# A graph network with experts on one core: 40 slots for the gathers of the convolutions, taken twenty at a time, and 24 slots for the message rows

### Which function is being tuned?

```python
x = x + segment_sum(edge_weight[:, None] * layernorm(x)[src], dst)      # weighted message sum
x = x + moe(layernorm(x))                                               # 8 experts, top 2
h = layernorm(x)
h = relu(gcn_conv(h, src, dst, W1, b1))                                 # convolution 1
h = layer_norm(gcn_conv(h, src, dst, W2, b2), gamma, beta)              # convolution 2
x = x + h
x = x + ffn_on_the_better_half(layernorm(x))
# gcn_conv: m = segment_sum((x * deg_out**-0.5 @ W)[src], dst); m * deg_in**-0.5 + b
```

### What does the change do?

Deeper rings, and one wait for twenty gathers.

The message stage uses 24 slots in place of 16, with one semaphore for four slots. The convolutions get a ring of their own of 40 slots (28 in the work buffer, 12 behind the first three tables), with one semaphore for each half. Gather i waits for the product of item i - 40, and the product waits for its gather only at the first item of each half, there for all twenty gathers of it.

```diff
-        WORK = 4900
+        WORK = 7200
+    UM, UC = 24, 40
+        GR = [work[:, 0:28 * (D + 1)].rearrange("p (u w) -> p u w", w=D + 1),
+              tables[:, 3 * NIP:3 * NIP + 12 * (D + 1)].rearrange("p (u w) -> p u w", w=D + 1)]
+        GC = [g_[:, u, :] for g_ in GR for u in range(g_.shape[1])]
...
             def gathers(tag, table):
                 for i in range(NI):
-                    u = i % U
-                    if i >= U:
-                        pool.wait_ge(z(f"{tag}_mm"), i + 1 - U)
-                    g.indirect_dma_start(G[:, u, 0:D], None, table,
+                    u = i % UC
+                    if i >= UC:
+                        pool.wait_ge(z(f"{tag}_mm"), i + 1 - UC)
+                    g.indirect_dma_start(GC[u][:, 0:D], None, table,
                                          bass.IndirectOffsetOnAxis(ap=SRCI[:, i:i + 1], axis=0)
-                                         ).then_inc(z(f"ring_dma{u}"), 16)
+                                         ).then_inc(z(f"conv_in{u // 20}"), 16)
...
             def item_products(tag):
                 for i in range(NI):
-                    u = i % U
+                    u = i % UC
                     pe.wait_ge(z(f"{tag}_oh"), i + 1)
-                    pe.wait_ge(z(f"ring_dma{u}"), 16 * (i // U + 1) + BEFORE[tag])
+                    if u % 20 == 0:
+                        pe.wait_ge(z(f"conv_in{u // 20}"), 320 * (i // UC + 1) + BEFORE[tag])
                     if i >= 8:
                         pe.wait_ge(z(f"{tag}_add"), i - 7)
-                    pe.matmul(ps[i % 8][:, 0:D + 1], OHP[:, i % (2 * OHN), :], G[:, u, 0:D + 1], start=True, stop=True
+                    pe.matmul(ps[i % 8][:, 0:D + 1], OHP[:, i % (2 * OHN), :], GC[u], start=True, stop=True
                               ).then_inc(z(f"{tag}_mm"), 1)
...
             for i in range(NI):                      # ScalarE, message stage
-                u = i % U
+                u = i % UM
                 act.wait_ge(z("m_mm"), i + 1)
-                if i >= U:
-                    act.wait_ge(z(f"ring_dma{u}"), 16 * (i // U))
+                if i >= UM and i % 4 == 0:
+                    act.wait_ge(z(f"ring_dma{u // 4}"), 64 * (i // UM))
                 a.activation(G[:, u, 0:D], ps[i % 3][:, 0:D], ACT.Copy, scale=WT[:, i:i + 1]).then_inc(z("m_row"), 1)
```

More of the change, by code:

```diff
@@ L71, in gnn_program @@
     NB8 = NI // 8
+    assert UM % 8 == 0 and NI % 8 == 0 and NI % UC == 0
     W = D + 2
@@ L183, in gnn_program @@
         OHP = ta[:, 0:2 * OHN * P].rearrange("p (s n) -> p s n", n=P)
-        G, BOH8 = carve(0, U * W, 2 * 222)
+        G, BOH8 = carve(0, UM * W, 2 * 222)
         G = G.rearrange("p (u w) -> p u w", w=W)
+        GR = [work[:, 0:28 * (D + 1)].rearrange("p (u w) -> p u w", w=D + 1),
+              tables[:, 3 * NIP:3 * NIP + 12 * (D + 1)].rearrange("p (u w) -> p u w", w=D + 1)]
+        GC = [g_[:, u, :] for g_ in GR for u in range(g_.shape[1])]
+        assert len(GC) == UC and 3 * NIP + 12 * (D + 1) <= 6144
         BOH8 = [BOH8[:, k * 222:(k + 1) * 222].bitcast(BF16)[:, 0:9 * T].rearrange("p (j t) -> p j t", t=T) for k in range(2)]
@@ L344, in gnn_program @@
         TILES_BEFORE = dict(rt=0, c1=T, c2=2 * T)
-        BEFORE = dict(p1=NI, p2=2 * NI)
+        BEFORE = dict(p1=0, p2=320 * (NI // UC))
         def expert(engine, j):
@@ L360, in landed @@
         def landed(eng, n):
-            for u in range(U):
-                eng.wait_ge(z(f"ring_dma{u}"), 16 * (n // U))
+            for u in range(0, UM, 4):
+                eng.wait_ge(z(f"ring_dma{u // 4}"), 64 * ((n - u + UM - 1) // UM))
         def quad_loads(eng, which, q0, n):
@@ L545, in _ @@
                                      G[:, u, :], None, bounds_check=BASE2 + E2 - 1, oob_is_err=False
-                                     ).then_inc(z(f"ring_dma{u}"), 16)
+                                     ).then_inc(z(f"ring_dma{u // 4}"), 16)
             def network(tag, tiles, tiles_before, table, target, **_):
@@ L1046, in sources @@
             def sources(n):
[L1048 to L1051, removed]
+                u0 = 8 * n % UM
+                if 8 * n >= UM:
+                    for u in range(u0, u0 + 8, 4):
+                        v.wait_ge(z(f"ring_dma{u // 4}"), 64 * (8 * n // UM))
                 v.tensor_copy(G[:, u0:u0 + 8, D + 1], SRCI[:, 8 * n:8 * n + 8]).then_inc(z("m_src"), 1)
@@ L1231, in onehot @@
                                     ).then_inc(z(f"{tag}_oh"), 1)
-                v.memset(G[:, :, D:D + 1], 1.0).then_inc(z(f"{tag}_one"), 1)
+                for g_ in GR:
+                    v.memset(g_[:, :, D:D + 1], 1.0).then_inc(z(f"{tag}_one"), 1)
                 for i in range(OHN):
@@ L1669, in item_products @@
             def item_products(tag):
-                pe.wait_ge(z(f"{tag}_one"), 1)
+                pe.wait_ge(z(f"{tag}_one"), 2)
                 for i in range(NI):
-                    u = i % U
+                    u = i % UC
                     pe.wait_ge(z(f"{tag}_oh"), i + 1)
-                    pe.wait_ge(z(f"ring_dma{u}"), 16 * (i // U + 1) + BEFORE[tag])
+                    if u % 20 == 0:
+                        pe.wait_ge(z(f"conv_in{u // 20}"), 320 * (i // UC + 1) + BEFORE[tag])
                     if i >= 8:
                         pe.wait_ge(z(f"{tag}_add"), i - 7)
-                    pe.matmul(ps[i % 8][:, 0:D + 1], OHP[:, i % (2 * OHN), :], G[:, u, 0:D + 1], start=True, stop=True
+                    pe.matmul(ps[i % 8][:, 0:D + 1], OHP[:, i % (2 * OHN), :], GC[u], start=True, stop=True
                               ).then_inc(z(f"{tag}_mm"), 1)
```

### What did one profiled run look like?

How to read it: one execution, slowest core, us unless ns; L and a number is a source line. 1 busy time by engine, 2 the same in 40 slices (tenths; PEclk the granted TensorE clock), 3 DMA queues, 4 the chain that set the end, 5 groups by cost and what they waited for, 6 DMA issues and landing times.

```text
span 5999.0 us, 57823 instructions
## 1 busy us (share of the span) xinstructions
PE 3961.7 (66%) x14288; PEld 2766.6 (46%) x14288; DVE 2590.7 (43%) x7945; ACT 990.6 (17%) x2354; POOL 3040.4 (51%) x2958
## 2 busy tenths in 40 slices
PE   1666667777787799999355565554655565655358
PEld 0334335656666588888132333332433232323257
DVE  8333235545576511111444444445444444444751
ACT  5233232222004422222100000000200000000422
POOL 0666666555100133333466666667366666665513
PEclk9777778989997899999667666666766766667769
DMA  2333336656685344443533333332233333333202
GB/s 77 107 106 107 105 112 190 184 180 192 210 248 179 110 115 107 115 108 96 148 92 92 92 92 91 93 91 78 89 92 92 92 92 92 92 93 95 85 15 32
DMA packets 326449, 672.32 MB, mean 112 GB/s; under 512 B 62226, under 2 KB 143635, under 8 KB 325998
## 3 DMA queue, kind: packets, MB, share of 16 engines
q0 software_dynamic: 153664, 378.10, 21.9%
q1 hardware_dynamic: 152014, 253.00, 14.2%
q10 hardware_dynamic: 20448, 37.52, 2.1%
HBM read 501.36 MB, written 174.87 MB: 113 GB/s over the span
## 4 chain that ended last, share of the span: by engine, by line
PE 18%; DVE 12%; another core or an unknown queue 12%; issue 5%; DVEq 4%; DMA 1%; ACT 1%; SPq 0%; POOLq 0%; POOL 0%; ACTq 0%
PE bank L1678 13%; DVE reg_b L1245 8%; DVEq L288 3%; DVE reg_a L1230 2%; PE bank L1633 2%; PE bank L1644 1%; PE bank L1605 1%; DVEq L1245 1%; DVE small L781 0%; DVE work L1392 0%; DMA conv_rows<-work 0%; PE bank L1666 0%; DVE work L1426 0%; ACT reg_b L645 0%
## 5 line engine op out<-in xcount | busy, mean ns | idle before, releaser
L1678 PE MATMUL bank<-work,reg_a 128*128 128x257 f32 x3520 | 1435.7, 546 | 1179.9 <-DVE reg_a L1230 844.7
L583 POOL DMA_INDIRECT work<-conv_rows,tables x1760 | 1670.0, 949 | 957.2 <-issue 379.9
L1678 PEld LDWEIGHTS bank<-work,reg_a 128*128 128x128 f32 x3520 | 782.4, 256 | 1833.2 <-DVE reg_a L1230 1220.9
L1245 DVE TENSOR_TENSOR reg_b<-reg_b,bank 128x257 f32 x1760 | 744.5, 423 | 1138.2 <-remote 712.2
L544 POOL DMA_INDIRECT messages<-work,small x880 | 886.9, 1008 | 538.3 <-ACT work L672 244.3
L1549 PE MATMUL bank<-reg_b,reg_a 128*128 x1760 | 610.1, 481 | 428.7 <-ACT work L672 205.4
L1230 DVE TENSOR_SCALAR reg_a<-iota,tables 128x128 f32<-128x128 f32 x1760 | 540.2, 307 | 273.2 <-issue 188.8
L1549 PEld LDWEIGHTS bank<-reg_b,reg_a 128*128 128x128 f32 x1760 | 365.6, 231 | 613.2 <-issue 572.5
L672 ACT ACTIVATE work<-bank,tables 128x256 f32<-128x256 f32 x880 | 397.7, 474 | 1047.0 <-PE bank L1549 641.5
L565 POOL DMA_INDIRECT residual_rows<-work,slot_t x112 | 177.9, 1589 | 478.1 <-DVE work L1214 304.9
L1562 PE MATMUL bank<-reg_b,reg_a 128*128 128x257 f32 x1544 | 394.1, 405 | 17.5 <-DVE reg_a L1099 16.9
(11 more groups left out here) (317 smaller groups left out, 3868.2 us busy)
## 6 DMA issues: line engine op xcount, KB each, us to landing
reg_b<-messages SPq DMA_DIRECT2D x316, 258.0 KB
reg_a<-in_L_ffn_W_dram SPq DMA_DIRECT2D x56, 1024.0 KB, 5.4
reg_a<-item_rows SPq DMA_DIRECT2D x110, 256.0 KB
work<-conv_rows,tables POOLq DMA_INDIRECT x1760
b_rows<-messages ACTq DMA_DIRECT2D x72, 258.0 KB
reg_b<-messages ACTq DMA_DIRECT2D x70, 258.0 KB
b_rows<-messages SPq DMA_DIRECT2D x56, 258.0 KB
messages<-work,small POOLq DMA_INDIRECT x880
```

The lines of the kernel that those rows point to most:

```text
L583: g.indirect_dma_start(G[:, u, 0:D], None, table, bass.IndirectOffsetOnAxis(ap=SRCI[:, i:i + 1], axis=0)).then_inc(z(f"ring_dma{u}"), 16)
L1245: v.tensor_tensor(acc, acc, ps[i % 8][:, 0:D + 1], ALU.add).then_inc(z(f"{tag}_add"), 1)
L1678: pe.matmul(ps[i % 8][:, 0:D + 1], OHP[:, i % (2 * OHN), :], G[:, u, 0:D + 1], start=True, stop=True).then_inc(z(f"{tag}_mm"), 1)
```

### How fast was the old version?

| | before |
|---|---|
| median of 3 runs | 5997.93 us |
| profiled execution, its own time | 6000.67 us |
| its span in the profile | 5999.0 us |
| TensorE busy | 3961.7 us (66%) |
| GpSimd busy | 3040.4 us (51%) |
| VectorE busy | 2590.7 us (43%) |
| gathers of both convolutions (L583) | 1760, first and last start at 2919.7 and 5528.5 us |
| scatters of messages (L544) | 880, first and last start at 147.9 and 1547.5 us |

### What was expected?

It took row gathers, queued in the DMA path at one per 1.43 us, to bound the convolutions. Adding 36 us for convolution ends and taking 10 off for the message stage, 5998 + 36 - 10 = 6024 us, between 5890 and 6055.

### What happened to the run time?

Change in run time: +0.83%.

The changed kernel took 6047.39 us (median of 10 runs, 6032.17 to 6051.31) against 5995.37 us before on the same chip (10 runs): the ratio is 1.0083 with a 95% interval of 1.0070 to 1.0096, so it is slower by 52 us. Its profiled execution took 6043.19 us, with a span of 6041.6 us, 42.6 us more than before.

The account below looks back on a forecast made before the run.

Parts of the forecast that it names:

- The pace did not move: Both convolutions: forty slots only lengthen the queue, so gathers keep 880 x 1.43 = 1258 us.
- Where the gathers wait: Convolutions: sixteen slots stay full, 16 x 1.43 = 23 us from gather to use, queued in the DMA path.
- The end of each convolution: Convolution ends: twenty items start only when the last has landed; 14 to 23 us each, about 36 in both.
- the nine items: First nine items, 18 matmuls in 10.67 us, said to keep up with 1.25 us; slow pace 1.19 us an item.
- The message stage: Message stage: the same queue seems to bind scatters at 1.47 us each; 24 slots for 16 may give back some 10 us.
- The sum: Whole kernel: 5998 + 36 - 10 = 6024 us; slower by over 0.3% given 0.46.
- The rival: Convolutions: forty slots bridge slow bursts, each falls by 158 us, about 5710 us; faster by over 0.3% given 0.32.

### Why the prediction's time came out inside its range, and where its steps held

The kernel became slower because the ring of forty slots is nearly full of landed rows when a convolution's last gather is issued: 24 to 27 more items are then left to multiply and add, at 0.77 us each, twice, while the gathers themselves are no faster.

**The pace did not move: right.** The prediction said that both convolutions keep about 1.43 us a gather with forty slots as with sixteen. Measured were 1.424 us before and 1.423 us after, from the first gather's start to the last one's.

**Where the gathers wait: wrong.** It put them in a queue in the DMA path, from a full ring of sixteen times 1.43 us. The ring was nearly full, but of landed rows: a gather's last packet ended 2.4 us after the start of its issue in the median and 3.8 us at most, in both kernels. With a quarter of the bytes the pace was the same, at 24 GB/s in place of 93. What was late was the word of TensorE's finished products, for which both VectorE's add and GpSimd's next gather wait. In the changed kernel 930 of the 1760 adds start more than 3 us after the end of their product (an end that the profile models). The word is late only while GpSimd issues above a rate. Where it could issue a gather each 1.17, 1.25 or 1.36 us, the pace came out at 1.42 to 1.44 us and the words were late, 885 adds of 1760 at 1.36 us. With every second gather left out (one each 1.55 us) the items ran at 0.78 us and 26 adds came so late, and with GpSimd spaced to 1.51 us 4. So the pace acts as a fixed 1.42 to 1.44 us a gather, which is why neither depth, bytes nor rows touch it. The conclusion, that forty slots only lengthen a queue, held, but the queue is of landed rows.

**The end of each convolution: near in size, wrong in cause.** It charged 28 to 46 us, about 36, to twenty items that may start only when all twenty have landed. The ends grew by 40.9 us in the profiled executions, but with TensorE waiting for four gathers at a time and forty slots kept, the kernel still took 6044 us. The main cause of the outcome is the depth of the ring. The ring is nearly always full, so when the last gather is issued about as many items as there are slots are still to be added: 13 or 14 before, 38 to 40 after, at 0.77 us each. That is 19.7 us more in convolution 1 and 21.2 us in convolution 2. With sixteen slots in runs of eight the time was 6010 us, 37 us back of 52. That run lies 12 us above the kernel before; its gathers took 11.6 us longer and its ends 5.0, while convolution 1 began 5.7 us earlier in its profiled execution. That 36 lies so near 40.9 is luck: the sum counted about 19 more items at each end, at 0.73 us or at 1.19, where there were 24 to 27 at 0.77. And 1.19 us is no pace of TensorE or VectorE: the nine items from which it was taken were waiting for gathers, one each 1.25 us. With twenty landed gathers ahead of it TensorE ran ten items in 6.96 us.

**The message stage: the step that failed outright.** The prediction gave 10 us back for 24 slots in place of 16, reading GpSimd's 1.47 us a scatter as the same queue in the DMA path. The stage took 1400.6 us before and 1399.7 after. When ScalarE begins a row, at most 11 of the rows before it have not landed yet, in both kernels, so sixteen slots were never full, and slots could not be what the stage lacked. The late word is seen here too: ScalarE begins 250 of its 880 rows more than 3 us after the end of their product before, 253 after. No run changed the rate of the scatters, so that they hold it up is not shown.

**The sum.** 36 - 10 = +26 us was forecast, +52 us measured (42.6 between the two profiled executions). The time lay within the stated range and the direction was right, but the rise was twice the one forecast. 5 us of the gap are the ends, 10 are the message stage that gave nothing; of the other 11, 9 lie between the medians and the profiled pair, and no run tells where. The rival, that forty slots bridge bursts and bring 5710 us, failed because GpSimd's stops of up to 5 us are no bursts of an outside cause: they come when it issues above the rate, and more slots only let it run further ahead.

**Open:** what serves a gather in 1.42 to 1.44 us, and why TensorE's word has to wait behind it while DMA landings do not (in convolution 1 of the kernel before, their semaphores rose 2.5 us after the start of the issue in the median). The runs bound it (not bytes, not rows, not slots; there at one gather in 1.36 us, gone at one in 1.51), but none looks inside.

### What carries over to other kernels?

Before deepening a ring, see what its slots hold. If they hold data that has landed and waits to be used, a deeper ring buys nothing in the steady state, as here, and adds its extra slots times the consumer's pace at every end. A wait whose releaser the profile can't name is worth a test that changes the suspect's rate and nothing else; bytes and rates are separate suspects. Measure such a test by the time from producer to consumer and not by the name of the releaser: with gathers at 1.36 us the unnamed waits fell by 459 us and nothing was faster.

### What did the hardware show that was not expected?

- Where GpSimd could issue an indirect gather each 1.17, 1.25 or 1.36 us, they ran at 1.42 to 1.44 us each over 880 of them, with 128 or 32 rows and with 1024 or 256 bytes a row. They landed 2.0 to 2.4 us after their issue in the median all the same.
- Meanwhile the semaphore of TensorE's products rose in steps of 5 to 6 us at the start of convolution 1, for products that had been started up to 26 us earlier. VectorE's signals to TensorE were not late: TensorE's product began within 0.1 us of the end of the one-hot for which it waited. In the kernel before, the first wait of VectorE of 5 us began after about nineteen gathers at full rate.
- At one gather each 1.51 or 1.55 us, 4 and 26 of 1760 adds began more than 3 us after their product's end; at the faster rates 857 or more did.
- A GpSimd addition of 24.49 us held one VectorE one-hot for 24.77 us, at the end of convolution 1.
